# Key mask of the second cross attention: a product over 128 rows in place of one row

## The edit

The tile of the mask and the tile of ones get 128 partitions in place of one. POOL zeroes the whole mask tile at the start of the stage, ahead of the zeroing of the key tiles; DVE then waits for that and writes the mask values to partition 0 as before. The line of the product is unchanged: it takes the whole tiles, so it now contracts over 128 rows, 127 of which hold zeros on the mask's side.

```diff
-            mask_u8, mask_add, ones = sb("mask_u8", [1, B * L], U8), sb("mask_add", [1, B, HG, L], BF16), sb("ones", [1, P], BF16)
+            mask_u8, mask_add, ones = sb("mask_u8", [1, B * L], U8), sb("mask_add", [P, B, HG, L], BF16), sb("ones", [P, P], BF16)
...
+        mask_zeroed = ctx.enter_context(nc.semaphore(f"x{layer}_mask_zeroed"))
...
         @block.gpsimd
         def _(pool):
+            if layer == 1:
+                pool.memset(mask_add[:, :, :, :], 0.0).then_inc(mask_zeroed, 1)
             for n in range(2):
                 pool.memset(keys[n][:, :, :], 0.0).then_inc(keys_zeroed, 1)
...
                 dve.wait_ge(mask_in, 16)
-                dve.tensor_scalar(mask_add[:, :, :, :], mask_u8[:, :].rearrange("p (b t) -> p b t", b=B).unsqueeze(2).broadcast_to([1, B, HG, L]),
+                dve.wait_ge(mask_zeroed, 1)
+                dve.tensor_scalar(mask_add[0:1, :, :, :], mask_u8[:, :].rearrange("p (b t) -> p b t", b=B).unsqueeze(2).broadcast_to([1, B, HG, L]),
                                   BIG16, -BIG16, ALU.mult, ALU.add).then_inc(mask_done, 1)
                 dve.memset(ones[:, :], 1.0).then_inc(mask_done, 1)
```

## The program it belongs to

```python
def _attn(q, k, v, mask):
    s = jnp.einsum('bqhd,bkhd->bhqk', q, k) * (1.0 / np.sqrt(HD))   # HD = 32, 16 heads
    s = jnp.where(mask, s, jnp.finfo(s.dtype).min)
    a = jax.nn.softmax(s, axis=-1)
    return jnp.einsum('bhqk,bkhd->bqhd', a, v)

xc = _ln(x, normc_w) * (1 + sc_x) + sh_x
qc = (xc @ cq_W).reshape(b, s, H, HD)
kc = (cond_tokens @ ck_W).reshape(b, LC, H, HD)                     # LC = 77 keys
vc = (cond_tokens @ cv_W).reshape(b, LC, H, HD)
cross = _attn(qc, kc, vc, cond_kv_mask[:, None, None, :]).reshape(b, s, d) @ co_W
x = x + g_x * cross
```

## Baseline

| | |
|---|---|
| time, median of 3 executions | 2737.27 us (2728.56 to 2740.75) |
| span of the profiled execution, the time it has for itself | 2743.4 us |
| PE busy | 2523.7 us (92%) |
| PEld busy | 1851.3 us (67%) |
| DVE busy | 1556.1 us (57%) |
| ACT busy | 1264.2 us (46%) |
| POOL busy | 1000.4 us (36%) |
| mask products, L975, 128 of them | first starts at 1565.4, last at 1950.9 us, median 300 ns |

### Its profile

The page is one execution under the profiler, slowest core; times in us unless marked ns, Lnnn a source line. Parts: engine busy times, 40 slices in busy tenths (PEclk is TensorE's granted clock), DMA queues, the critical chain, the costliest instruction groups (busy, mean ns, idle before and its releaser), DMA issues. The chain is left out here.

```text
span 2743.4 us, 45387 instructions
## 1 busy us (share of the span) xinstructions
PE 2523.7 (92%) x13712; PEld 1851.3 (67%) x13712; DVE 1556.1 (57%) x4076; ACT 1264.2 (46%) x2712; POOL 1000.4 (36%) x1233
## 2 busy tenths in 40 slices
PE   7689999769999999999997699999789999999997
PEld 4367676457776767767675456666468888888886
DVE  3268787466666666675665377776454334433442
ACT  1145554248787777877777344444232111111110
POOL 0024444335656566665765134344301001110111
PEclk9889999879999999999999899999889999999999
DMA  9511222143232332323322212212142011101100
GB/s 270 158 51 60 79 74 78 57 122 98 70 93 72 89 97 76 89 69 98 97 69 60 82 46 85 73 61 76 63 135 77 4 46 50 50 10 39 50 35 16
DMA packets 129477, 207.43 MB, mean 76 GB/s; under 512 B 39903, under 2 KB 40672, under 8 KB 129264
## 3 DMA queue, kind: packets, MB, share of 16 engines
q1 hardware_dynamic: 119023, 171.36, 21.8%
q0 software_dynamic: 10240, 33.56, 3.2%
HBM read 115.87 MB, written 38.65 MB: 56 GB/s over the span
## 5 line engine op out<-in xcount | busy, mean ns | idle before, releaser
L1370 DVE CUSTOM_DVE_ANT_0 s_scores<-s_ps_score,s_mask_add 128x512 f32<-128x512 f32 x512 | 334.4, 687 | 278.8 <-PE s_ps_score L1439 275.4
L1254 POOL TENSOR_SCALAR s_probs<-s_probs,s_inv 128x512 f32<-128x512 f32 x512 | 350.0, 697 | 311.6 <-DVE s_inv L1377 310.4
L1297 ACT ACTIVATE s_probs<-s_scores,s_low_score 128x512 f32<-128x512 f32 x512 | 366.1, 717 | 83.8 <-DVE s_low_score L1370 64.8
L1619 ACT ACTIVATE m_hid<-m_ps_hid,m_b 128x512 f32<-128x512 f32 x128 | 88.3, 690 | 573.5 <-PE m_ps_hid L104 536.1
L1306 ACT COPY s_probs_t<-s_ps_turn 128x512 f32<-128x512 f32 x512 | 271.8, 581 | 141.7 <-PE s_ps_turn L1449 141.7
L795 POOL TENSOR_TENSOR x_probs<-x_probs,x_inv 128x308 f32<-128x308 f32 x256 | 195.5, 767 | 351.3 <-DVE x_inv L902 349.6
L1449 PE MATMUL s_ps_turn<-ident,s_probs 128*128 128x128 f32 x2048 | 276.6, 279 | 37.4 <-ACT s_probs_t L1306 37.4
L1449 PEld LDWEIGHTS s_ps_turn<-ident,s_probs 128*128 128x128 f32 x2048 | 236.9, 143 | 109.7 <-issue 58.6
L847 ACT ACTIVATE x_probs<-x_scores 128x308 f32<-128x308 f32 x256 | 118.1, 461 | 354.1 <-DVE x_scores L912 352.9
L1647 DVE CAST m_hh<-m_hid 128x512 fp32r<-128x512 f32 x128 | 54.3, 424 | 372.6 <-ACT m_hid L1619 372.6
L1591 POOL TENSOR_TENSOR m_res<-m_res,m_gated 128x512 f32<-128x512 f32 x32 | 41.5, 1296 | 485.9 <-DVE m_gated L1660 485.4
(11 more groups left out here) (164 smaller groups left out, 5357.9 us busy)
## 6 DMA issues: line engine op xcount, KB each, us to landing
s_stack<-s_high_part SPq DMA_DIRECT2D x512, 64.0 KB, 2.0
x_after_cross<-x_res POOLq DMA_DIRECT2D x64, 256.0 KB, 2.3
norm_x<-x_after_cross SPq DMA_DIRECT2D x16, 1024.0 KB, 8.1
s_stack<-s_with_cos SPq DMA_DIRECT2D x256, 64.0 KB, 2.0
p_w<-L_xcond_adaLN_W SPq DMA_DIRECT2D x9, 1024.0 KB, 14.9
norm_x<-x SPq DMA_DIRECT2D x8, 1024.0 KB, 5.2
x_res<-x SPq DMA_DIRECT2D x8, 1024.0 KB, 5.3
s_res<-x_after_cross SPq DMA_DIRECT2D x8, 1024.0 KB, 6.8
```

The source lines that it names most:

```text
L1254: pool.tensor_scalar(tile, tile, inv[:, n % PR:n % PR + 1], 0.0, ALU.mult, ALU.add).then_inc(probs_done.sem, 1)
L1297: act.activation(probs[:, n % PR, :], scores[:, n % 2, :], ACT.Exp, bias=low_score[:, n % PR:n % PR + 1], scale=-1.0, accum_out=sums[:, n ...
L1370: dve.tensor_tensor_reduce(scores[:, n % 2, :], score_ps[n % 2][:, :], mask_add[:, 2 * half + n % 2, :], 1.0, BIG, ALU.add, ALU.min, low_s ...
```

## Expected

PE was taken to bound the second cross attention. Closing two gaps takes 27 us off, against about 1 us for zeroing and 1 us for small waits, leaving 25 us: 2737 - 25 = 2712 us, range 2702 to 2736.

## Measured

New time over old: 0.9906, so faster.

| | before | after |
|---|---|---|
| median time | 2733.97 us (2728.56 to 2740.75, 4 runs) | 2709.23 us (2703.52 to 2711.14, 4 runs) |
| ratio to before, 95% interval | | 0.9906 (0.9888 to 0.9925) |
| span of the profiled execution | 2743.4 us | 2708.2 us |
| PE busy | 2523.7 us | 2485.3 us |
| DVE busy | 1556.1 us | 1555.7 us |

A forecast was written before the change was run, and what follows sets the result against it.

The forecast's parts named there:

- PE is the limit of the stage: Second cross attention: PE busy 50.00 of 50 us, DVE next at 36.74, so time taken from PE's stream comes off the end.
- The mask product costs 0.34 us a step: Score to turn on PE: 0.85 us with the mask, 0.51 without; one bfloat16 pass about 0.13, two gaps the other 0.21.
- The term forecast at 27 us: Second cross attention on PE: both gaps close, 128 products times 0.21 us, 27 us off.
- The gaps come from the change of the product's shape from 128 rows to 1 and back: Around the mask product on PE: with 128 rows the shape stays, both gaps close, and the zero rows cost nothing.
- The array runs empty at the change: Reading of the two gaps around the mask product, 0.21 us a step: PE's array runs empty when the shape changes.
- The rival that the type makes the gaps: Mask product: float32 to bfloat16 and back makes the gaps; none or one closes, 2724 to 2738 us; no separate chance given.
- The zeroing on POOL costs 1 us: Start of the stage: new zeroing delays keys and mask at most 2.2 us, of which 1 us reaches PE.
- About 1 us comes back as small waits: Second cross attention: about 1 us more may come back as small waits for DVE and POOL.
- Slower, by a clock that falls when the array is busier: Part of the stage: lower granted clock, with gaps staying and zeroing delaying 2.2 us; 2753 us; slower by over 0.5%: 0.03.

## Review

### Why the prediction was right

The forecast was 2712 us, between 2702 and 2736; 2709.23 us were measured. The mechanism was right; two terms of the sum were too small, one on each side, and they nearly cancel. That the number came so close is in part luck. Point by point:

- *PE is the limit of the stage, so time that leaves its stream leaves the end.* This held. PE is busy for 239.94 of 240 us in the middle of the stage after the change, at a granted clock of 1.00, and the stage went from 451.2 to 424.6 us.
- *The mask product costs 0.34 us a step, of which 0.13 is the pass and 0.21 are two gaps.* The two gaps are 0.20 us: score to mask went from 0.62 to 0.52 us and mask to turn from 0.23 to 0.13. The 0.01 us comes from taking 0.51 us for the score's two passes, from one place in the first cross attention; the median there, and in the kernel after, is 0.52. But the working stopped at the start of the turn, and **a third distance went unseen**: the second product of the turn started 0.17 us after the first and now starts 0.11 us after it. The drawn duration of the turn had it, 0.66 us with the mask and 0.60 us without. A step gains 0.26 us. The term forecast at 27 us is 31.3 us when the three distances are added up over all steps.
- *The gaps come from the change of the product's shape from 128 rows to 1 and back.* **This is the main cause, and it is shown:** with the product alone put back to one row, and all the rest of the change kept, the kernel took 2737.82 us and had all three distances again; with 64 rows it did the same (2735.76 us), with 96 rows it kept the gain (2705.52 us). The forecast spoke of one row; the runs say more: at 1 and at 64 rows the product leaves the shape of its neighbours, at 96 and 128 it shares it. With the one-row product issued twice in a row, the second cost only its bare pass of 0.13 us, so the loss is at the two changes and not in the product.
- *The array runs empty at the change.* This reading is not shown as such. What the traces show is that the next weight load doesn't run ahead: it begins at most 0.01 us before its product, where it began 0.26 and 0.13 us before. The mask's load takes 0.09 us as drawn, close to the 0.10 us of a gap, and no run separates an array that empties from a weight load that is no longer hidden.
- *The rival that the type makes the gaps, float32 to bfloat16 and back.* It fell in the trace after: the product is bfloat16 there too, between float32 ones, and the gaps are closed.
- *The zeroing on POOL costs 1 us.* This is not isolated. From the first instruction of the stage to the first score product it is 26.2 us before and 27.3 after. But the kernels with one and with 64 rows, which zero the same tile, took 25.9 us, and the one with 96 rows 27.8. The mean granted clock of that stretch was 0.80 before, 0.74 with one and with 64 rows and 0.71 after, so the clock moves it by as much as the zeroing could. By the times the zeroing can't be told from zero: the kernel with the product alone put back to one row has the ratio 0.9999 to before.
- *About 1 us comes back as small waits.* It was 3.3 us: PE's idle time from the first score to the MLP rose from 22.55 to 25.82 us.
- *Slower, by a clock that falls when the array is busier.* It didn't happen: the mean granted clock from the first score to the MLP was 0.96 before and after, and 1.00 in the middle of the stage.

The sum by stage: 1.1 us more up to the first score, 27.7 us less from there to the MLP (425.1 us become 397.4), 26.6 in all. The 27.7 us are 31.0 us of PE's busy time less 3.3 us of new idle time. The three distances account for the 31.0 us within what can be read.

One stage of one trace is no better than its clock. The kernel with the product put back to one row took 444.4 us for the stage, where the kernel before took 451.2 with the same distances: its mean clock from the first score to the MLP was 0.98 against 0.96. Against that kernel the stage is only 19.8 us shorter. The comparison of before and after is fair because both had 0.96.

The Trainium skill has the rule in TensorEngine Tiling (Array Packing), under Key Properties: "Changing tiling mode (not just tile) drains the TensorE." The same page, under Available Configurations, lists row tilings of 128, 64 and 32 rows. The runs agree as far as they go: 1 and 64 rows behave as another mode than 128, and 96 rows do not; the draining itself is not seen in a trace. None of the kernels here asks for a tile by name; the number of rows of the operands was enough.

### What to carry to other kernels

A small product between large ones costs its pass and two changes of shape, here 0.13 us and 2 x 0.10 us at full clock, and 0.06 us more inside the product group that follows. Where the rows can be filled up with zeros, take the height of the neighbours (96 rows did as well as 128): the bare pass was 0.13 us with 128 rows and with one. Measure by the distance from start to start, from the product before to one well behind the small product, and by how far ahead the weight load begins, since the drawn duration of the small product showed nothing; and count it only where PE is the limit.

### What the runs showed of the hardware beside that

**A score behind the values product is slower too.** The values product uses 32 columns of the array (shape 77*32). The score after it needs more time to the mask product, in the kernel after too:

```profile
1704.37 0.61 PE L1000 MATMUL x_ps_att<-x_probs_t,x_vals 77*32 77x512 f32 x4
1704.91 0.79 PE L976 MATMUL x_ps_score<-x_keys,x_queries 128*128 128x308 f32 x2
1705.54 0.29 PE L979 MATMUL x_ps_score<-x_mask_add,x_ones 128*128 x1
```

0.63 us from score to mask in place of 0.52. The extra lies between the two passes of the score, as it lay between the first two products of the turn. No run here changed that product, so that the change of columns is the cause is read from the rows and not tested.

**POOL and DVE got into each other's way.** DVE's writing of the mask to one partition seems to stand still while POOL zeroes a tile. Before, it began as POOL went on to the second of its memsets:

```profile
1538.57 1.12 POOL L780 MEMSET x_keys<- 128x1232 f32 x1 [4.88 <-POOLq L1044]
...
1539.78 2.27 DVE L871 TENSOR_SCALAR x_mask_add<-x_mask_u 1x2464 bf16<-1x2464 uint8 x1 [8.28 <-DMA x_mask_u<-mask_BxS_bf]
```

After, it waits for the zeroing of its own tile, and then runs beside two more memsets:

```profile
1531.42 2.15 POOL L781 MEMSET x_mask_add<- 128x2464 bf16 x1 [4.89 <-POOLq L1048]
...
1533.51 2.18 POOL L783 MEMSET x_keys<- 128x1232 f32 x2
1533.68 3.31 DVE L875 TENSOR_SCALAR x_mask_add<-x_mask_u 1x2464 bf16<-1x2464 uint8 x1 [9.35 <-POOL x_mask_add L781]
```

It takes 3.31 us in place of 2.27, longer by about one memset of 1.12 us. In the kernel with 64 rows it went the other way round:

```profile
1535.16 3.48 POOL L783 MEMSET x_keys<- 128x1232 f32 x2
1535.32 2.24 DVE L875 TENSOR_SCALAR x_mask_add<-x_mask_u 1x2464 bf16<-1x2464 uint8 x1 [9.35 <-POOL x_mask_add L781]
```

There the two memsets took 3.48 us in place of 2.18 and DVE's write only 2.24: one of the two instructions got through first and the other stood. The Trainium skill, in SBUF — State Buffer under Terms, tells of a port pair of VectorE and GpSimd that is "Lock-allocated, exclusive, held for the full instruction"; these rows fit that, though no run shows which ports DVE's write used. Where DVE's write was the short one, the first dense product came 10.00 us after the start of the stage, and 10.53 us where it was the long one. In the time of the whole kernel that can't be told from zero.
